# Clears between the last row scatters, another order of the first loads, and one signal for each product of an expert pair

## The edit

1. **First loads.** SP issues everything in the order: context of the first two batches, key weights, value weights, context of the other two, query weights, `x`, and so on. ScalarE's queue carries only the constants. ScalarE waits for the constants and takes the tanh at its group 6, and scales the output weights at group 12 (before: 8). VectorE converts constants after its group 7, and does its first statistics after group 5 (before: 3).
2. **Clears.** After each of the last 54 row scatters GpSimd clears 320 bf16 elements of each partition of `bias_o`, which is no longer needed. Each clear waits for the one before it.
3. **Signals and order.** `s_step` becomes three semaphores. A step does the up product (`s_eu`), the transposition (`s_rt`) and then the down product (`s_ed`). `h_t` has three buffers in place of two, and the up product of pair p waits for the hidden values of pair p-2.
4. **Shared work.** The four up tasks of the last block leave the loop (24 tasks, the last in step 89) and follow it, each into a PSUM bank of its own; ScalarE saves them there.
5. **Tail.** VectorE sums all six parts of tiles 28 and 29 by itself, ahead of the last shared additions; TensorE sums only for tiles 30 and 31. The last down tasks use two banks.
6. In VectorE's loop `pick_rows` stands ahead of `save_out`; they fall on even and on odd steps.

```diff
+PAUSE = 320
-LATE = [(i, s) for i in range(FULL, NBLK) for s in range(8) if i >= GAP or s >= 4][:-TB]
+LATE = [(i, s) for i in range(FULL, NBLK) for s in range(8) if i >= GAP or s >= 4][:-2 * TB]
...
+            load_ctx(0)
             sp.dma_start(wk, w_k).then_inc(s_wk, 16)
             sp.dma_start(wv, w_v).then_inc(s_wv, 16)
+            load_ctx(2)
+            sp.dma_start(wq, w_q).then_inc(s_wq, 16)
             load_x(0)
-            sp.dma_start(wq, w_q).then_inc(s_wq, 16)
             load_x_t(0)
...
                 if p >= 6:
-                    sp.wait_ge(s_step, ROWS_T + p - 6)
+                    sp.wait_ge(s_rt, p - 5)
...
+            def pause():
+                if paused[0]:
+                    pool.wait_ge(s_pause, paused[0])
+                else:
+                    pool.wait_ge(s_xb, NT)
+                paused[0] += 1
+                nc.gpsimd.memset(bias_o[:].bitcast(BF16)[:, 0:PAUSE], 0.0).then_inc(s_pause, 1)
...
             for i in range((NT + 2 - 11) * TOPK, NT * TOPK):
                 scatter(i)
+                pause()
...
                 pool.wait_ge(s_ey[p % 2], p // 2 + 1)
-                pool.wait_ge(s_step, min(DOWN + p + 2, N_PAIRS + 4))
+                pool.wait_ge(s_ed, min(p + 3, N_PAIRS))
...
+                if g == 6:
+                    act.wait_ge(s_const, 16 * 6)
+                    A.activation(tanh_g[:], gates[:], ACT.Tanh).then_inc(s_tanh, 1)
+                    act.drain()
...
+            for s in range(4):
+                hidden_late(LAST, s)
...
             def relu_square(p):
-                dve.wait_ge(s_step, UP + p)
+                dve.wait_ge(s_eu, p + 1)
...
+            for i in range(2):
+                g = sums[:, i, :, :]
+                dve.wait_ge(s_pl2[i], 16)
+                V.tensor_tensor(g[:, 0:3, :], g[:, 0:3, :], g[:, 3:6, :], ALU.add)
...
             def expert_up(p):
                 pe.wait_ge(s_xts, p + 1)
                 pe.wait_ge(s_ewu, p + 1)
+                if p >= 2:
+                    pe.wait_ge(s_eht, p - 1)
...
-            rows_t(0).then_inc(s_step, 1)
-            rows_t(1).then_inc(s_step, 1)
+            rows_t(0).then_inc(s_rt, 1)
+            rows_t(1).then_inc(s_rt, 1)
             for p in range(N_PAIRS + 2):
+                if p < N_PAIRS:
+                    expert_up(p).then_inc(s_eu, 1)
+                if p + 2 < N_PAIRS:
+                    rows_t(p + 2).then_inc(s_rt, 1)
                 if p >= 2:
-                    last = expert_down(p - 2)
-                if p < N_PAIRS:
-                    last = expert_up(p)
-                if p + 2 < N_PAIRS:
-                    last = rows_t(p + 2)
-                last.then_inc(s_step, 1)
+                    expert_down(p - 2).then_inc(s_ed, 1)
...
+            for s in range(4):
+                if s in (0, 2):
+                    pe.wait_ge((s_xts, s_eht)[s // 2], N_PAIRS)
+                up_late(LAST, s)
             for t in range(NT - TB, NT):
                 down_late(t)
-            for t in range(N_LAST):
+            for t in range(2, N_LAST):
```

More of the change, by code:

```diff
@@ L306, in x2t_bank, with down_bank, up_bank @@
             return 5 if j == 0 else 6 if b < NBLK - 1 else 4
+        def down_bank(t):
+            return 4 if t >= NT - TB and t % 2 else 5
+        def up_bank(i, s):
+            return 4 if i < LAST else s
         def xt(p):
@@ L332, in load_x_t, with load_ctx @@
                 sp.dma_start(xt_in[:, 8 * i:8 * i + 8, :, :], x_t[:, 8 * i:8 * i + 8, :, :]).then_inc(s_xt[i], 16)
+            def load_ctx(b):
+                for c in range(2):
+                    sp.dma_start(ctx_w[:, c, b:b + 2, P:P + J],
+                                 ctx_t[:, c, b * J:(b + 2) * J].rearrange("p (b j) -> p b j", b=2)).then_inc(s_ctx[b // 2], 16)
+            load_ctx(0)
             sp.dma_start(wk, w_k).then_inc(s_wk, 16)
             sp.dma_start(wv, w_v).then_inc(s_wv, 16)
+            load_ctx(2)
+            sp.dma_start(wq, w_q).then_inc(s_wq, 16)
             load_x(0)
-            sp.dma_start(wq, w_q).then_inc(s_wq, 16)
             load_x_t(0)
@@ L699, in newton, with constants @@
                     dve.drain()
[L701 to L708, removed]
+            def constants():
+                dve.wait_ge(s_const, 16 * 6)
+                dve.wait_ge(s_tanh, 1)
+                dve.wait_ge(s_mrow, 16)
+                V.tensor_scalar(mask_bf[:].rearrange("p b j -> p (b j)"), mask_u8, -1.0, MASKED / DH, ALU.add, ALU.mult).then_inc(s_mask, 1)
+                V.tensor_copy(tri_bf[:], cst[:, C_TRI:C_TRI + P])
+                V.tensor_scalar(bias_o[:], bias_o[:], tanh_g[:, 0:1], None, ALU.mult)
+                dve.wait_ge(s_clr, 1)
+                V.memset(pad_row[:, R_BASE:R_BASE + 1], 1.0).then_inc(s_ready, 1)
             def stats(t):
@@ L737, in _ @@
                     norm_in_scale(0, 4)
+                if g == 7:
+                    constants()
                 if g == 11:
@@ L1066, in _ @@
                     relu_square(p)
+                if p % 2 == 0 and p < N_PAIRS:
+                    pick_rows(p // 2)
                 if p >= 3 and p % 2:
                     save_out(p - 2)
-                if p % 2 == 0 and p < N_PAIRS:
-                    pick_rows(p // 2)
                 if p in SHARED_STEP and SHARED_STEP[p][1] >= 4:
@@ L1081, in _ @@
                         dve.drain()
-            for t in range(NT - TB, NT):
+            for i in range(2):
+                g = sums[:, i, :, :]
+                dve.wait_ge(s_pl2[i], 16)
+                V.tensor_tensor(g[:, 0:3, :], g[:, 0:3, :], g[:, 3:6, :], ALU.add)
+                dve.drain()
+                V.tensor_tensor(g[:, 0, :], g[:, 0, :], g[:, 1, :], ALU.add)
+                dve.drain()
+                V.tensor_tensor(g[:, 0, :], g[:, 0, :], g[:, 2, :], ALU.add)
+                dve.drain()
+            for t in range(NT - TB, NT - 2):
+                add_late(t)
+                dve.drain()
+                V.tensor_tensor(x_all[:, t, :], x_all[:, t, :], sums[:, t - NT + N_LAST, 0, :], ALU.add).then_inc(s_fin, 1)
+            for t in range(NT - 2, NT):
                 add_late(t)
             dve.drain()
-            for t in range(NT - N_LAST, NT):
-                g = sums[:, t - NT + N_LAST, :, :]
-                dve.wait_ge(s_pl2[t - NT + N_LAST], 16)
+            for i in range(2, N_LAST):
+                t = NT - N_LAST + i
+                g = sums[:, i, :, :]
+                dve.wait_ge(s_pl2[i], 16)
                 V.tensor_tensor(g[:, 0, :], g[:, 0, :], g[:, 1, :], ALU.add)
```

50 lines of the change are left out of this document (25 added, 25 removed).

## The program it belongs to

```python
x = x + tanh(g_xattn) * cross_attention(layernorm(x), ctx, mask)     # 8 heads of 64, 154 context tokens
y = layernorm(x)                                                     # 4096 tokens of 256
combine = top6_of_32_experts(sigmoid(y @ gate_w.T), e_bias)          # 4 of 8 groups, weights normalised, x 2.5
h = relu(y @ up_w[e].T) ** 2 * combine[:, e]                         # 128 wide, for every expert e
shared = relu(y @ shared_up.T) ** 2 @ shared_down.T                  # 512 wide
x = x + tanh(g_ffn) * (sum_e h @ down_w[e].T + shared)
```

## Where the time went without the edit

| What | Value |
|---|---|
| Median of three runs | 759.53 us |
| Time of the profiled execution | 762.32 us |
| Its span, from first to last instruction | 760.5 us |
| TensorE | 705.1 us busy (93%) |
| VectorE | 518.9 us (68%) |
| ScalarE | 454.1 us (60%) |
| GpSimd | 469.1 us (62%) |
| HBM traffic over the span | 194 GB/s |
| Mean granted TensorE clock | 0.989 |

### Profiler output for the unedited kernel

How to read it: one execution, slowest core, us unless ns; L and a number is a source line. 1 busy time by engine, 2 the same in 40 slices (tenths; PEclk the granted TensorE clock), 3 DMA queues, 4 the chain that set the end, 5 groups by cost and what they waited for, 6 DMA issues and landing times.

```text
span 760.5 us, 17775 instructions
## 1 busy us (share of the span) xinstructions
PE 705.1 (93%) x5416; PEld 600.7 (79%) x5416; DVE 518.9 (68%) x1783; ACT 454.1 (60%) x1299; POOL 469.1 (62%) x478
## 2 busy tenths in 40 slices
PE   7979898999999999989998999999998999999968
PEld 7768797888888888775674898988897788888756
DVE  0757578787878787876461556555567788888783
ACT  0257576778787878773515556566655666566620
POOL 1235442466666666577777477777775777777671
PEclk9999999999999999999999999999999999999998
DMA  9970000135222222354759866656689999999854
GB/s 311 376 227 1 1 3 1 54 105 190 89 96 93 91 91 91 110 189 158 275 176 303 227 212 194 207 169 185 211 262 290 327 325 351 316 369 315 261 208 153
DMA packets 78238, 144.74 MB, mean 190 GB/s; under 512 B 13750, under 2 KB 60097, under 8 KB 77120
## 3 DMA queue, kind: packets, MB, share of 16 engines
q1 hardware_dynamic: 51472, 67.46, 28.7%
q0 software_dynamic: 19968, 52.34, 18.8%
q10 hardware_dynamic: 6704, 23.80, 9.4%
HBM read 78.00 MB, written 69.73 MB: 194 GB/s over the span
## 4 chain that ended last, share of the span: by engine, by line
PE 46%; DVE 17%; DMA 9%; POOL 7%; issue 7%; ACT 6%; DVEq 6%; SPq 2%; ACTq 1%; POOLq 0%
PE ps L1428 8%; PE ps L1413 7%; POOL routed_rows L443 7%; DMA mid<-routed_rows 7%; PE ps L1401 4%; PE ps L1223 4%; PE ps L1213 4%; PE ps L1309 4%; ACT att L529 3%; PE ps L1167 3%; PE ps L1113 2%; PE ps L1200 2%; DMA gate_w<-in_gate_t 2%; DVEq L1076 2%; PE ps L1299 2%
## 5 line engine op out<-in xcount | busy, mean ns | idle before, releaser
L443 POOL DMA_INDIRECT routed_rows<-x_n,slots x120 | 119.9, 999 | 68.1 <-issue 31.6
L479 POOL DMA_INDIRECT token_parts<-hid,place x112 | 114.6, 1024 | 50.6 <-issue 26.2
L1428 PE MATMUL ps<-big,att 128*128 x448 | 118.8, 388 | 6.7 <-DVE picked L1049 3.2
L627 ACT ACTIVATE att<-ps 128x512 f32<-128x512 f32 x96 | 57.3, 597 | 97.4 <-PE ps L1401 96.2
L1413 PEld LDWEIGHTS ps<-att 128*128 128x128 f32 x768 | 100.8, 192 | 5.0
L1413 PE MATMUL ps<-att 128*128 128x128 f32 x768 | 101.2, 275 | 0.0
L1428 PEld LDWEIGHTS ps<-big,att 128*128 128x128 f32 x448 | 78.4, 190 | 27.0 <-issue 20.2
L529 ACT ACTIVATE att<-ps,nmax,rstd 128x154 f32<-128x154 f32 x176 | 82.0, 494 | 13.4 <-DVE nmax L756 13.2
L1213 PE MATMUL ps<-att,big 128*64 128x128 f32 x1024 | 70.3, 280 | 16.0 <-ACT att L546 11.3
L640 ACT ACTIVATE att<-big 128x256 f32 x224 | 80.1, 408 | 1.9 <-issue 1.2
L1213 PEld LDWEIGHTS ps<-att,big 128*64 128x64 f32 x1024 | 59.6, 138 | 23.5 <-ACT att L546 13.8
(11 more groups left out here) (252 smaller groups left out, 1450.4 us busy)
## 6 DMA issues: line engine op xcount, KB each, us to landing
mid<-routed_rows SPq DMA_DIRECT2D x224, 138.0 KB
big<-token_parts ACTq DMA_DIRECT2D x19, 768.0 KB, 7.2
x_n<-token_parts ACTq DMA_DIRECT2D x9, 768.0 KB
routed_rows<-pad_row SPq DMA_DIRECT2D x1, 4416.0 KB
routed_rows<-pad_row SPq DMA_DIRECT2D x32, 138.0 KB
x_all<-in_x SPq DMA_DIRECT2D x4, 1024.0 KB, 12.9
big<-in_x_t SPq DMA_DIRECT2D x4, 1024.0 KB, 15.6
big<-in_w_moe SPq DMA_DIRECT2D x2, 2048.0 KB, 8.8
```

Source lines behind the costliest of these rows:

```text
L443: nc.gpsimd.indirect_dma_start(rows, bass.IndirectOffsetOnAxis(ap=slots[:, t, k:k + 1], axis=0), normed(t), None).then_inc(s_sca[t // TB % ...
L479: nc.gpsimd.indirect_dma_start(parts, bass.IndirectOffsetOnAxis(ap=place[:, p // 2 % 8, p % 2 * 2 + j:p % 2 * 2 + j + 1], axis=0), y_sb[p ...
L627: A.activation(xt(p), ps[:, p % 2, :], ACT.Copy).then_inc(s_xts, 1)
L1428: ins = M(ps[:, 6 + p % 2, j * D:(j + 1) * D], h_t[:, p % 2, j * P:(j + 1) * P], w_exp[:, bass.ds(e, 1), 256:512].rearrange("p a n -> p (a ...
```

## A guess before measuring

TensorE's own work was taken to bound the loop, and GpSimd's queue, a load and TensorE's sums the end. From the median 759.5, -6.0 + 1.1 - 1.0 - 4.6 = -10.5 gave 749.0 us, range 744 to 763.

## Measured

Run time went down by 1.6%.

The changed kernel ran four times beside four runs of the kernel before: median 749.12 us (746.82 to 749.76) against 762.19 (757.47 to 766.26). The ratio is 0.9843, 95% interval [0.9803, 0.9883], so some 12 us less. Forecast was 749.0, range 744 to 763. The profiled execution took 748.79 us; its span is 746.3, against 760.5 before. The median of before was 759.53 when the prediction was made; the parts summed to -10.5, and 12 to 14 were measured. That the forecast lies within 0.2 us of the median is luck: the sum is 2.6 us short of the 13.1 between the medians, and the median that it started from was 2.7 us lower than the one measured beside the result. Of the kernels further down, a few executions were slow as a whole (in each batch one of before took 1177 us or more); they are in the medians and not in the ratios.

What follows compares the result with a forecast made beforehand.

Steps and rivals of the forecast that it cites:

- Head, -6.0: First loads: context and key weights first let TensorE start at 6.06 and remove idle time; 6.0 us less.
- Clears, +1.1: GpSimd's 54 row scatters: clears at 0.36 us each delay pair 14's rows, stalling TensorE 1.1 us.
- the threshold, 0.34 us each: Row scatters: clears cost time only from 0.34 us each; beyond it, each further 0.1 us costs 5.4 us.
- The exclusion of which the Trainium skill speaks: Routing beside clears: GpSimd and 2-port VectorE instructions exclude each other; +1.4 us, left out of the sum.
- Signals and order, -1.0: Expert loop: VectorE starts after the up product, giving row loads about 0.44 us more lead; 1.0 us less.
- Shared ups and tail, -4.6: Loop end and tail: ups moved behind the loop, earlier scatters and one remaining sum; 4.6 us less.
- the 1.9 us for the up of step 93: Late expert loop: without that step's shared up, GpSimd may start pair 90 earlier by 1.9 us.
- (a): Rival at SP's wait ahead of pair 14: clears hold row loads; at 0.79 us each, 772 us; 12%.
- (b): Rival at the row scatters: clears of 0.42 to 0.6 us give back half the gain; about 756 us; 18%.
- (c): Rival in the tail: GpSimd's end doesn't move, as DMA engines are full; 4.6 us lost, 753.6 us; 15%.
- (d): Rival in the head: constants still arrive last and VectorE's centring is late by 3 us; 752 us; 5%.
- the 35.1 forecast: End of the head: first loads, keys, values and queries were summed to end at 35.1 us, before 41.1.

Runs made afterwards that it cites:

- e10_oldhead: The changed kernel with the old first loads and the old places of tanh and constants; median 754.6 us, ratio to before 0.989.
- e2_clears: The kernel before with the 54 clears alone; median 760.4 us, ratio to before 0.999.
- e5_onesignal: The changed kernel, new order kept, with one semaphore raised at the end of each step; median 755.5 us, ratio to before 0.995.
- e11_signals: The kernel before with the new order, three signals and the third buffer for hidden values; median 756.6 us, ratio to before 0.992.
- e9_savefirst: The kernel before with ScalarE saving finished down products ahead of copying the gathered rows' transposition; median 760.0 us, ratio to before 0.996.
- e4_oldorder: The changed kernel, its three signals kept, with each step in the old order down, up, rows; median 751.3 us, ratio to before 0.988.
- e7_upsinloop: The changed kernel with the last block's four shared up products back in the loop; median 752.9 us, ratio to before 0.989.
- e8_twoclears: The changed kernel with two clears behind each of the 54 scatters; median 775.2 us, ratio to before 1.016.

## Afterwards

### Why the prediction was right, point by point

- **Head, -6.0.** Right: 5.2 us at the first score, 3.7 to 5.5 in the whole (`e10_oldhead`). Short of 6.0 since the keys started at 7.77 and not at 6.06: the sum had the context ready earlier, but not the key weights later, at 7.7; the warm-up, too, ended at 6.78. What the Trainium skill says on the page "DMA: Bandwidth & Descriptors", section "Issuing engines are not separate DMA queues", leaves no gain in bandwidth from moving the context to SP, and the trace agrees: TensorE has the first context and the key weights at 7.7 us, against 7.4 before. The gain is one of order, the hole of 3.61 us that closed. The low clock behind the hole, 1.9 us, was in the rows but went unnamed: the sum took the short times for the new head and 41.1 as it stood for the old.
- **Clears, +1.1.** The mechanism and the threshold, 0.34 us each, were right, as 0.24 without a wait and 0.66 with one of 16.6 show. The size was off: I took the row, 0.36, and the gap shrank by 0.14. So the cost is none. The exclusion of which the Trainium skill speaks, page "SBUF — State Buffer", section "Who interferes with whom", didn't show as the 1.4 us worked out from it: from the first score to the first rows it took 372.9 us with the clears (372.8 in `e2_clears`) and 373.0 without them.
- **Signals and order, -1.0.** The step that failed. I wrote: "The loop is TensorE's own work; a change of order there can win little", and gave 1.0 for more lead of the row loads. Measured were some 6 us (`e5_onesignal`, `e11_signals`; with their uncertainty 3 to 9), and the row-load waits grew to 12.3 instead of shrinking. The sum had left out two things: the save of ScalarE behind which every second down product stood, worth 3.1 of the 6 us in the first fifty steps of `e11_signals` and about 3 us in all by `e9_savefirst`, and the separate signals, worth 6 us in `e5_onesignal` with the steps as short as ever. What the order itself is worth beside the signals isn't settled (2.2 us, within the noise, in `e4_oldorder`). Among the first fifty a long step was never more than 0.37 us longer than a short one. The list of waits of the kernel before puts only 0.4 us down to ScalarE's save; its size could be read from the starts of the down products alone.
- **Shared ups and tail, -4.6.** Right in what follows the last scatter: ups behind the loop, a load, one sum. `e7_upsinloop` puts the ups at 3.7. By the terms, pair 90 was to come 6.0 - 1.1 + 1.0 + 1.9 = 7.8 us earlier and came 8.6; the last scatter 9.2 and came 10.0. The pairs between gained 1.4, as GpSimd still waited in between. That these times fit is luck: by `e7_upsinloop` the 1.9 us for the up of step 93 brought pair 90 no earlier at all, while the clears cost nothing instead of 1.1, and order and signals brought it 3.0 us forward in `e11_signals` (681.27) instead of 1.0. Most of what was missing lies behind the last scatter: 1.3 forecast, 4.2 measured (760.5 - 744.68 = 15.8 against 746.3 - 734.69 = 11.6). The load is issued 1.7 us after the last scatter's end, not 2.9, and the sum ran at full clock, 1.99: TensorE had been idle for 1.91 us, and where it showed 3.78 it had been so for 4.13 or 4.89 (`e7_upsinloop`). I had taken the low clock. The length of the idle time just before is not all of it: in the kernel before the eight products at 744.64 also took 3.78, after 0.58 us of idleness, within the same stretch at the low clock. Nor is the old tail's length one number: in the six kernels that have it, 12.3 to 18.0 us pass from the last scatter to the end, in the seven with the whole new one 11.6 to 13.1. The sums moved to VectorE (part 5) were never taken away by themselves, so their share isn't shown.
- **The parts don't add up.** Taken away one at a time they cost 5.5 + 6.3 + 3.7 - 0.5 = 15.0 us by medians, and together they brought 13.1; each has some 3 us of uncertainty, and the tail's sums and the place of `pick_rows` (parts 5 and 6) aren't in it, so that alone proves nothing. Once steps are short or the ups are out, the loop takes 302 to 309 us in whatever mixture (before 312.5): what one part gains, row loads or hidden values take back as waits, with the DMA engines at 0.97.
- **The rivals.** (a) and (b) fall with 0.24 us a clear, though `e8_twoclears` shows (a) to be near. (c) falls as a forecast of the time, since the end behind the last scatter gained 4.2 us. Its claim that GpSimd's end doesn't move held as far as the ups go: it is as early with them in the loop (735.54 against 734.69, behind a head 2.0 us slower). (d) falls: no wait for constants is left, and the first score came only 0.7 us after the 35.1 forecast, so VectorE's centring held nothing up by more than that.

### What to carry to other kernels

A step of a pipeline that is a few tenths longer every fourth time hardly shows in a list of waits: list the starts of one instruction over many steps and look for the ones that don't fit, then for what ends just before them on another engine. When one semaphore tells of the end of a step, everything behind it starts with the last of its products: give each product its own (6 us of 755 here). Look also for which of several loads lands last: here it was the context before, and the key weights after. And price a filler on a queue against the moment at which its last user is wanted; below that threshold it was free here; above it every tenth of a microsecond counts 54 times, and in `e8_twoclears` more, since ScalarE waited for work behind it on that queue.

### What was not expected of the hardware

- A clear between two indirect transfers shortens the gap before the next one from 0.30 to 0.16 us, so 0.38 of work costs 0.24.
- TensorE's granted clock fell in the sparse stage from 41 to 60 us in some executions (0.67 to 0.94) and in others of kernels with the same head not at all. Behind the hole in the head, from 21 to 26 us, it was 0.66 in the kernel before, after 3.61 us of idleness, and 1.00 in `e10_oldhead`, after 3.33; in `e11_signals` it fell after 3.20 (0.79 from 19 to 27 us).
